# Two of four mask transposes behind the scaling of the messages, in the gate stage of a graph layer

**Profile.** The page is one execution under the profiler, slowest core; times in us unless marked ns, Lnnn a source line. Parts: engine busy times, 40 slices in busy tenths (PEclk is TensorE's granted clock), DMA queues, the critical chain, the costliest instruction groups (busy, mean ns, idle before and its releaser), DMA issues.

```text
span 2136.6 us, 31803 instructions
## 1 busy us (share of the span) xinstructions
PE 2040.3 (95%) x10722; PEld 1109.5 (52%) x10722; DVE 1523.2 (71%) x2229; ACT 915.0 (43%) x1368; POOL 495.3 (23%) x341
## 2 busy tenths in 40 slices
PE   1889999999999999999799999999999999999997
PEld 1754646464646555554454554545545455454553
DVE  7656565656656566566678888888888888888885
ACT  2533323323233332320455555555555555555553
POOL 2122221313031312131012212222222222222221
PEclk9899999999999999999899999999999999999999
DMA  4001212111111111210643544535345353453531
GB/s 144 33 20 43 76 40 74 44 39 69 49 59 59 57 61 49 79 42 21 138 98 70 109 89 88 113 69 113 81 95 108 70 116 77 100 104 72 118 74 25
DMA packets 249493, 159.57 MB, mean 75 GB/s; under 512 B 140949, under 2 KB 223786, under 8 KB 249194
## 3 DMA queue, kind: packets, MB, share of 16 engines
q1 hardware_dynamic: 231658, 125.17, 25.8%
q10 hardware_dynamic: 17152, 33.56, 4.2%
q0 software_dynamic: 640, 0.28, 0.1%
HBM read 108.63 MB, written 50.33 MB: 74 GB/s over the span
## 4 chain that ended last, share of the span: by engine, by line
PE 50%; DVE 0%; ACT 0%; POOL 0%; issue 0%; POOLq 0%; DVEq 0%; ACTq 0%
PE pg L1664 35%; PE px L1707 8%; PE pu L1684 4%; PE pu L1674 2%; PE pu L1697 1%; POOL al L1337 0%; DVE ex L1572 0%; DVE mg L1560 0%; ACT ah L1425 0%; POOLq L1173 0%; ACT L1420 0%; DVE mg L1557 0%; ACT ex L1420 0%; ACT lin_right L1407 0%; ACT sf L1404 0%
## 5 line engine op out<-in xcount | busy, mean ns | idle before, releaser
L1104 PE MATMUL kp<-ch,w_room 128*128 128x512 f16 (+1 forms) x1472 | 500.1, 340 | 12.9 <-POOL cl L765 7.6
L1104 PE MATMUL kp<-cl,w_room 128*128 128x512 f16 (+1 forms) x1472 | 499.8, 340 | 0.0
L1104 PE MATMUL kp<-ch,w2l 128*128 128x512 f16 (+1 forms) x1472 | 499.4, 339 | 0.0
L1337 POOL TENSOR_TENSOR al<-ex,ah 128x512 f16<-128x512 f32 x128 | 163.8, 1280 | 648.6 <-ACT ah L1425 648.6
L1104 PEld LDWEIGHTS kp<-ch,w_room 128*128 128x128 f16 x1472 | 143.9, 98 | 127.8 <-POOL cl L765 7.7
L1104 PEld LDWEIGHTS kp<-ch,w2l 128*128 128x128 f16 x1472 | 143.9, 98 | 115.9 <-issue 1.7
L1104 PEld LDWEIGHTS kp<-cl,w_room 128*128 128x128 f16 x1472 | 143.9, 98 | 112.9 <-issue 1.1
L1572 DVE SCALAR_TENSOR_TENSOR ex<-ex,mask_t 128x512 f32<-128x512 f32 x128 | 138.1, 1079 | 49.3 <-ACT ex L1420 45.1
L765 POOL TENSOR_TENSOR cl<-y,ch 128x520 f16<-128x520 f32 (+1 forms) x56 | 88.5, 1598 | 361.8 <-ACT ch L798 361.8
L765 POOL TENSOR_TENSOR cl<-mix,ch 128x1056 f16<-128x1056 f32 (+2 forms) x48 | 90.9, 1894 | 284.1 <-ACT ch L798 284.1
L1425 ACT ACTIVATE ah<-ex 128x512 f16<-128x512 f32 x128 | 80.6, 630 | 174.5 <-DVE ex L1572 172.3
(11 more groups left out here) (286 smaller groups left out, 3924.1 us busy)
## 6 DMA issues: line engine op xcount, KB each, us to landing
xa<-in_x SPq DMA_DIRECT2D x32, 512.0 KB, 3.3
h_scratch<-h ACTq DMA_DIRECT2D x32, 512.0 KB, 2.8
conv_scratch<-co_room ACTq DMA_DIRECT2D x16, 1024.0 KB, 4.7
h_next<-h_scratch SPq DMA_DIRECT2D x32, 512.0 KB, 4.6
adj<-in_adj SPq DMA_DIRECT2D x64, 256.0 KB, 6.5
out_t<-in_x SPq DMA_DIRECT2D x128, 128.0 KB, 3.0
xc_t<-conv_scratch SPq DMA_DIRECT2D x32, 512.0 KB, 8.5
adj_t<-in_adj SPq DMA_DIRECT2D x64, 256.0 KB, 6.7
```

Of the source, the lines that this page charges most:

```text
L1104: last = nc.tensor.matmul(bank, w[:, TAP0[p] + t, k, ob * P:(ob + 1) * P], c[:, k, :, t:t + width], start=(i == 0), stop=(i == len(steps) ...
L1337: nc.gpsimd.tensor_tensor(al[m % 2][:, :], ex[m % 2][:, :], ah[m % 2][:, :], ALU.subtract)\
```

**Old kernel.**

| | before |
|---|---|
| median of 3 runs | 2139.74 us (2139.59 to 2140.11) |
| profiled execution, its time and its span | 2138.37 us, 2136.6 us |
| TensorE (PE) matmul busy | 2040.3 us, 95% |
| VectorE (DVE) busy | 1523.2 us, 71% |
| ScalarE (ACT) busy | 915.0 us, 43% |
| GpSimd (POOL) busy | 495.3 us, 23% |
| one pass of the gate stage, transposes to transposes (1605.38 to 1638.93) | 33.55 us |
| weight loads of L1707 idle until `al` was ready, between 1200 and 2100 us | 11.7 us in 26 waits |

**Computes.**

```python
s = x @ w_se.T + b_se
sq = jnp.sum(s * s, axis=-1)
dist = sq[:, :, None] + sq[:, None, :] - 2.0 * jnp.einsum('bnd,bmd->bnm', s, s)
A = jnp.exp(-dist) * mask
msg = jax.nn.relu(x @ w_msg.T + b_msg)
x_nmp = jnp.einsum('bnm,bmd->bnd', A, msg)
x_in = jnp.concatenate([x_conv, x_nmp], axis=-1)
gi = x_in @ w_ih.T + b_ih
gh = x @ w_hh.T + b_hh
...
r = jax.nn.sigmoid(gi_r + gh_r)
z = jax.nn.sigmoid(gi_z + gh_z)
nn_ = jnp.tanh(gi_n + r * gh_n)
return (1.0 - z) * nn_ + z * x
```

**Modification.** On VectorE, in `both` of the gate stage, the transposes of blocks 2 and 3 are issued behind `message_scale(n)` and ahead of `gate_add(b, 0)`. Blocks 0 and 1 stay where they were. No instruction is added or dropped.

```diff
                 if n is not None:
-                    for j in range(NB):
+                    for j in range(2):
                         mask_turn(n, j)
                 if b is not None:
                     gate_mul(b, 0)
                 if n is not None:
                     s_split(n)
                     message_scale(n)
+                    for j in range(2, NB):
+                        mask_turn(n, j)
                 if b is not None:
                     gate_add(b, 0)
```

**Forecast.** The prediction took TensorE and the chain through mask, `ah` and `al` as balanced bounds of a pass; 31 x 2.0 = 62 us on 2139.7 us made 2202 us. It forecast 2200 us, range 2182 to 2208 us.

**Effect.** The kernel now needs 2.6% more time.

The changed kernel takes 2195.99 us (2195.29 to 2196.41, 4 runs); the kernel before took 2139.66 us beside it. The ratio is 1.0263, with a 95% interval of 1.0245 to 1.0281: 56.3 us slower. The profiled execution took 2196.41 us, its span is 2194.6 us.

A forecast was written before the change was run, and what follows sets the result against it.

The forecast's parts named there:

- TensorE had nothing in hand: Gate stage: in a pass of 33.55 us TensorE's only visible wait is 0.49 us, ahead of the last aggregated block.
- the removal ahead of `s_split` frees nothing: VectorE ahead of `s_split`: taking two transposes away only lengthens its idle time for `sf` from 1.63 to about 3.6 us.
- block 0 had 0.2 us of slack and block 3 none: GpSimd's `al` to TensorE: 0.2 us of slack for block 0 against 2.0 us of delay, no slack for block 3.
- the wait of 1.25 us ahead of the last mask multiply absorbs nothing: VectorE, last mask multiply: the exponential awaited depends on VectorE's own mask of block 2, so the 1.25 us absorbs nothing.
- the delay at the first mask multiply is the full 2.0 us: VectorE behind `message_scale` runs without a gap, so the first mask multiply and all behind it start 2.0 us later.
- the sum of 2202 us: Gate stage, 31 full passes: 31 x 2.0 = 62 us, added to 2139.7 us, gives 2202 us.
- a repacking of ScalarE and VectorE that swallows the delay: Gate stage: mask waits and fewer GpSimd collisions swallow the delay; time stays about 2140 us; within 0.2% had chance 0.04.

**Why the prediction was right, and where its sum was off.**

The kernel got 56.3 us slower. The main cause: two transposes, 2.03 us of VectorE, were put between the arrival of `sf` (ScalarE's result that `s_split` waits for) and the first mask multiply (`mask(n, 0)`), on the path that sets the length of a pass, and 1.83 us of them arrived in every pass. With the two transposes added there and kept in their old place as well, the kernel took 2192.31 us beside 2137.89 us, 54.4 us more: the addition alone makes the cost, to within what the two measurements resolve.

- That TensorE had nothing in hand. Held. It was busy 334.99 of 335.00 us before, with one wait of a weight load, 0.49 us, ahead of the last block; now it waits 1.58 us for `al`, GpSimd's part of block 0 (the first of four blocks of nodes), in every pass. A wait added anywhere on the chain that feeds it had to show in the time.
- That the removal ahead of `s_split` frees nothing. Held. VectorE's idle time for `sf` went from 1.63 to 3.57 us. With the transposes kept there and added behind as well, that idle time was 1.1 us and the kernel still lost 54.4 us, so that taking them away had saved nothing. Splitting the transposes costs nothing either: with the second pair behind `gate_mul` but still ahead of that wait the kernel took 2137.74 us beside 2137.89 us.
- That block 0 had 0.2 us of slack and block 3 none. Held for block 3; for block 0 the slack was smaller. Between the end of `al` and TensorE's start stood 0.20 us, or 0.28 us in every other pass, and 0.15 us stand there even when TensorE waits for `al`: only 0.05 to 0.13 us were free. In the changed kernel `al` of block 0 took 1.47 us instead of 1.33 us, which used that up, so the delay reached TensorE undiminished. The wait now shows ahead of block 0; with the transposes put behind the first mask multiply block 0 came in time, the wait moved to block 3, and the kernel still took 2178.48 us beside 2138.73 us.
- That the wait of 1.25 us ahead of the last mask multiply absorbs nothing. Held for work put in ahead of it: it is 1.25 us in the changed kernel too. It was room for work put into it: one transpose there gave 2139.60 us, and the same transpose behind the scaling gave 2163.48 us, both beside 2137.89 us.
- That the delay at the first mask multiply is the full 2.0 us, because VectorE runs up to it without a gap. This step was off. Ahead of it VectorE had waited 0.2 us for the first exponential (0.81 us between starts, now 0.59 us), and that much of the 2.03 us was taken up. The term was 2.0 us a pass and measured 1.83 us; 31 x 1.83 = 56.7 us instead of 62 us. The forecast of 2200 us, a little under the sum of 2202 us, was 4 us above 2195.99 us. One transpose there fits the same sum: 1.01 - 0.2 = 0.8 us, and 25.6 / 31 = 0.83 us measured.
- The way by which the prediction could have failed, a repacking of ScalarE and VectorE that swallows the delay, did not come about behind the scaling. With the transposes behind the first mask multiply a part of it did: a VectorE multiply that had run beside GpSimd for 1.46 us ran alone in 0.69 us, and 1.28 us a pass were lost instead of 2.0 us. The two sizes fit (2.03 - 0.77 = 1.26 us); no run changed the collision alone.

**What to carry to other kernels.**

Before an operation is moved in an engine's queue, look for the wait that bounds the stretch on either side of it: work ahead of a wait that ends late is free and its removal is worth nothing as long as the wait stays, and work behind it arrives in full where the rest of the path has no slack. An idle gap gives room only to what is put into it; the same gap absorbs nothing of a delay that comes through the chain that makes it. Small waits that no list names are read from the distance of two starts, and they are the first thing to take off the sum.

**What was not expected of the hardware.**

How long a VectorE operation takes can depend on whether a GpSimd operation falls beside it. The multiply of L1514 (`oo<-zg,oo`) reads two tiles of SBUF and takes 0.69 us alone and 1.46 us when `al` starts 0.4 us ahead of it (before, 1619.57 and 1619.99). It then ends at 1621.45, 0.55 us behind the end of `al` at 1620.90. The two transposes, which read one tile each, took 2.10 us with `al` inside them when they stood behind the first mask multiply, and 2.10 us with GpSimd idle when they stood behind the gate multiply, ahead of the wait for `sf`. The Trainium skill, "SBUF — State Buffer", section "Who interferes with whom", says that a VectorE instruction with two SBUF inputs contends with a GpSimd instruction that reads SBUF, and that one with at most one SBUF input, outside the 2-port modes, does not. This case's traces agree: 1.46 us against 0.69 us for the first kind, 2.10 us beside `al` against 2.10 us without it for the transposes, which have one SBUF input.
